# The seam between layer 0 and layer 1 of a perceiver kernel: late batches' steps placed at other points of the vector, GpSimd and tensor programs

**Trace summary.** One profiled execution on the slowest core, in us unless ns is written; L12 is line 12 of the kernel. 1 busy time (PEld: TensorE's weight loads), 2 busy tenths in 40 slices (PEclk: granted clock), 3 DMA queues, 4 the chain that ended last, 5 costly groups with the idle time before them and its releaser, 6 DMA issues.

```text
span 441.7 us, 11649 instructions
## 1 busy us (share of the span) xinstructions
PE 375.0 (85%) x4698; PEld 250.9 (57%) x4698; DVE 312.3 (71%) x733; ACT 255.4 (58%) x427; POOL 119.9 (27%) x214
## 2 busy tenths in 40 slices
PE   1989797856868888999999999899996877999997
PEld 0667566645425554555555555555553444899996
DVE  4447445684888779899999999898389897453321
ACT  1364427163115766777777887787745684534442
POOL 3241928376372101200000000000107557311000
PEclk9999989999557999999999999999998899999999
DMA  7989392842882333545544554443303000000000
GB/s 241 371 284 278 114 325 65 286 115 82 293 176 76 80 73 90 116 114 120 115 109 92 133 112 99 108 118 98 98 1 96 1 2 1 0 2 1 13 1 12
DMA packets 31093, 49.83 MB, mean 113 GB/s; under 512 B 6480, under 2 KB 20120, under 8 KB 29144
## 3 DMA queue, kind: packets, MB, share of 16 engines
q1 hardware_dynamic: 30480, 48.84, 39.9%
q10 hardware_dynamic: 432, 0.20, 0.5%
q0 software_dynamic: 128, 0.06, 0.1%
HBM read 36.97 MB, written 12.12 MB: 111 GB/s over the span
## 4 chain that ended last, share of the span: by engine, by line
PE 46%; DVE 30%; ACT 8%; issue 6%; POOL 4%; DMA 3%; SPq 2%; DVEq 0%; ACTq 0%; POOLq 0%
DVE tC L1526 19%; PE ps L2432 7%; PE ps L2415 6%; PE ps L1342 6%; PE ps L1295 4%; ACT arena L1505 4%; PE ps L371 3%; PE ps L1325 2%; PE ps L411 2%; PE ps L383 2%; PE ps L387 2%; DMA arena<-in_ctx_t 2%; SPq L1262 2%; DVE arena L721 1%; ACT arena L1466 1%
## 5 line engine op out<-in xcount | busy, mean ns | idle before, releaser
L1526 DVE TENSOR_REDUCE tC<-ps 128x1 f32<-128x512 f32 x256 | 161.2, 684 | 23.3 <-PE ps L1295 22.9
L1505 ACT ACTIVATE arena<-ps 128x1024 f32<-128x1024 f32 x128 | 129.5, 1023 | 35.1 <-PE ps L1325 31.9
L1342 PE MATMUL ps<-arena 128*9 128x128 f32 x2048 | 81.0, 276 | 7.1 <-ACT arena L1505 6.2
L1295 PE MATMUL ps<-arena 64*128 64x512 bf16 x256 | 65.2, 408 | 2.4 <-DVE tC L1526 1.2
L1342 PEld LDWEIGHTS ps<-arena 128*9 128x9 f32 x2048 | 43.5, 90 | 23.7 <-ACT arena L1505 11.6
L1325 PE MATMUL ps<-arena 64*128 64x128 bf16 x1024 | 56.1, 219 | 0.0
L1325 PEld LDWEIGHTS ps<-arena 64*128 64x128 bf16 x1024 | 40.3, 95 | 12.8 <-ACT arena L1505 1.3
L2465 ACT ACTIVATE arena<-ps,EC 128x256 f32<-128x256 f32 x64 | 26.0, 473 | 22.0 <-PE ps L2415 22.0
L1295 PEld LDWEIGHTS ps<-arena 64*128 64x128 bf16 x256 | 17.8, 93 | 36.3 <-issue 22.4
L1639 POOL TENSOR_TENSOR tC<-tC 128x4 bf16<-128x4 f32 x16 | 3.4, 210 | 122.9 <-DVE tC L1530 122.9
L2531 DVE SCALAR_TENSOR_TENSOR xN<-ps,small,xN 128x128 f32<-128x128 f32 x32 | 9.8, 347 | 31.2 <-PE ps L2432 31.1
(11 more groups left out here) (277 smaller groups left out, 561.1 us busy)
## 6 DMA issues: line engine op xcount, KB each, us to landing
k_parts_d<-arena SPq DMA_DIRECT2D x4, 1536.0 KB, 7.2
arena<-k_parts_d SPq DMA_DIRECT2D x32, 192.0 KB
v_units<-arena SPq DMA_DIRECT2D x4, 1152.0 KB, 9.6
arena<-v_units SPq DMA_DIRECT2D x16, 288.0 KB, 7.1
arena<-in_ctx_t SPq DMA_DIRECT2D x8, 512.0 KB, 6.5
arena<-in_ctx SPq DMA_DIRECT2D x8, 512.0 KB, 9.1
arena<-k_parts_d SPq DMA_DIRECT2D x32, 128.0 KB
arena<-in_w SPq DMA_DIRECT2D x16, 256.0 KB, 3.6
```

The source lines that it names most:

```text
L1295: pe.matmul(bank(ring_bank("chunk", c)), q_of(n, 0)[rows, g_, :], k_slot[u][rows, g_, k_ * BANK:(k_ + 1) * BANK], start=True, stop=True).t ...
L1342: m = pe.matmul(ps[32 * h_:32 * h_ + PV_COLS, 6 * BANK:6 * BANK + 128], v_slot[u][:, kt * HQ * PV_COLS + h_ * PV_COLS:kt * HQ * PV_COLS + ...
L1505: act.activation(p_ring[k2 % 4], ps[:, 2 * BANK * (k2 % 2):2 * BANK * (k2 % 2) + 2 * BANK], ACT.Exp).then_inc(sem("exp1"), 1)
L1526: v.tensor_reduce(chunk_max[n % 2][:, at:at + 1], bank(ring_bank("chunk", c)), AX.X, ALU.max, negate=True).then_inc(sem("max_taken"), 1)
```

**Starting point.**

| what | value |
|---|---|
| profiled execution, time | 443.57 us |
| its span | 441.7 us |
| PE, VectorE, ScalarE, GpSimd busy | 85%, 71%, 58%, 27% |
| 107 to 111 us: PE, VectorE, GpSimd busy; granted clock | 1.10, 3.08, 0.54 us of 4.00; 0.94 |
| 111 to 120 us: the same | 8.31, 7.76, 2.29 us of 9.00; 0.50 |
| 120 to 133 us: the same | 8.17, 10.71, 9.33 us of 13.00; 0.50 |
| 133 to 140 us: the same | 6.65, 5.34, 1.72 us of 7.00; 0.66 |
| maximum of a chunk (L1526, VectorE) | 684 ns, 256 times |
| power for the heads (L966, GpSimd, 128x32) | 5454 ns, 4 times |

**Computes.**

```python
x = x + _L0_xattn_ref(_layernorm(x), ctx_1024, ctx_1024, mask_1xSxS2_ff0, ...)   # "x0_new"
x = x + _L0_attn_ref(_layernorm(x), gain, w_q, w_k, w_v, w_o)                    # steps a_*, "x1_new"
x = x + _L0_ffn_ref(_layernorm(x), W_r, W_k, W_v, mu_r, mu_k)                    # steps f_*, "x2_new"
x = x + _L1_xattn_ref(_layernorm(x), ctx_1024, ctx_1024, mask_Bx1x1xS2_fk0, ...) # steps q_*, rows/cols/values chunks
x = x + _L1_attn_ref(_layernorm(x), ...)
x = x + _L1_ffn_ref(_layernorm(x), ...)

# in _L0_attn_ref, q and k are normalized head by head:
w = jnp.sqrt(jnp.sum(jnp.square(x), axis=axis, keepdims=True))
w = EPS + w / np.sqrt(red)
return x / w
# in _L0_ffn_ref:
r = sigmoid(einsum(xr, W_r)); k = einsum(xk, W_k)
out = r * einsum(square(relu(k)), W_v)
```

**Patch.**

- In the passes of layer 0, batch a_'s sums for the feed-forward norm stand right behind batch i_'s sums on VectorE, and its norm ahead of the second masking; GpSimd takes its root ahead of the query parts.
- The power of the head norms is two instructions of 128x16 in place of one of 128x32, and VectorE waits for both. In layer 1's opening the root of batch 2's query norm stands between the two.
- In the last pass batch 1's value product stands one context group sooner on PE, and VectorE finishes batch 1's feed-forward part (f_out) ahead of the head scaling of batch 2; the masking and shift of batch 2's channel scores stand there too.
- In layer 1's opening batch 3's sums and norm, batch 2's probabilities and batch 1's query norm stand ahead of the first maximum on VectorE, and the remaining steps stand one to three chunks sooner on PE and VectorE, most of them two.

```diff
--- before.py
+++ after.py
@@ -69,7 +69,7 @@
             "a_in_pe": [("a_t", 1), ("a_qkv", 1)],
             "a_pe": [("a_scores", 1), ("a_mo", 1), ("a_out", 1)],
             "a_act": [("a_T", 1), ("a_sq", 1), ("a_vT", 1), ("a_exp", 1), ("a_mo_sb", 1)],
-            "a_pool": [("a_ln_rstd", 1), ("a_headn", 1)],
+            "a_pool": [("a_ln_rstd", 1), ("a_headn", 2)],
             "f_dve": [("f_ln_stats", 1), ("f_ln_mv", 1), ("f_ln_ve", 1), ("f_ln_xh", 1), ("f_mix", 2), ("f_out", 1),
                       ("x2_new", 1), ("q_ln_stats", 1), ("q_ln_mv", 1), ("q_ln_ve", 1), ("q_ln_xh", 1)],
             "f_pe": [("f_t", 1), ("f_rk", 1), ("f_v", 1), ("q_t", 1), ("q1", 1)],
@@ -529,8 +529,10 @@
                 context_pe(pe, i_, 0)
                 if i_ + 1 < B:
                     scores_pe(pe, i_ + 1, 0)
+                elif f_ >= 0:
+                    f_value_pe(pe, f_)
                 context_pe(pe, i_, 1)
-                if f_ >= 0:
+                if i_ + 1 < B and f_ >= 0:
                     f_value_pe(pe, f_)
                 if a_ >= 0 and i_ + 1 < B:
                     a_scores_pe(pe, a_)
@@ -773,7 +775,7 @@
 
         def a_scaled_dve(v, b):
 
-            v.wait_ge(*at("a_headn", b))
+            v.wait_ge(*at("a_headn", b, 2))
             v.tensor_scalar(head_w, head_n, 1.0 / math.sqrt(HD), EPS_W, ALU.mult, ALU.add).then_inc(line("a_headw"), 1)
             v.wait_ge(*at("a_headw", b))
             v.reciprocal(head_r, head_w).then_inc(line("a_headr"), 1)
@@ -934,20 +936,20 @@
                     if a_ >= 0:
                         a_out_dve(v, a_)
                     a_sums_dve(v, i_)
+                    if a_ >= 0:
+                        f_sums_dve(v, a_)
                     key_rest_dve(v, i_ + 1, 0)
                     a_norm_dve(v, i_)
                     if f_ >= 0:
                         values_dve(v, i_ + 1, 1)
                         key_rest_dve(v, i_ + 1, 1)
+                    if a_ >= 0:
+                        ln_norm_dve(v, "f_ln", a_)
                     masked_dve(v, i_ + 1, 1)
                     shift_dve(v, i_ + 1)
-                    if a_ >= 0:
-                        f_sums_dve(v, a_)
                     if f_ < 0:
                         values_dve(v, i_ + 1, 1)
                         key_rest_dve(v, i_ + 1, 1)
-                    if a_ >= 0:
-                        ln_norm_dve(v, "f_ln", a_)
                     values_dve(v, i_ + 1, 2)
                     key_rest_dve(v, i_ + 1, 2)
                     a_heads_dve(v, i_)
@@ -956,14 +958,17 @@
                     if a_ >= 0:
                         f_mix_dve(v, a_)
                 else:
+                    f_out_dve(v, f_)
                     a_scaled_dve(v, a_)
+                    a_shift_dve(v, a_)
                     finish0_dve(v, i_)
 
 
-        def a_root_pool(g, b):
-
+        def a_root_pool(g, b, side):
+
+            at_ = slice(16 * side, 16 * side + 16)
             g.wait_ge(*at("a_headsq", b))
-            g.tensor_tensor(head_n, head_sq, half, ALU.pow).then_inc(line("a_headn"), 1)
+            g.tensor_tensor(head_n[:, at_], head_sq[:, at_], half[:, at_], ALU.pow).then_inc(line("a_headn"), 1)
 
         def f_mix_pool(g, b):
             g.wait_ge(*at("f_T", b))
@@ -1015,16 +1020,17 @@
                         ln_root_pool(g, "q_ln", f_)
                         out_bias_pool(g, f_)
                     ln_root_pool(g, "a_ln", i_)
+                    if a_ >= 0:
+                        ln_root_pool(g, "f_ln", a_)
                     if f_ >= 0:
                         q_bias_pool(g)
                         q_parts_pool(g, f_)
-                    if a_ >= 0:
-                        ln_root_pool(g, "f_ln", a_)
                     key_third_pool(g, i_ + 1, 0)
                     key_third_pool(g, i_ + 1, 1)
                     if a_ >= 0:
                         f_mix_pool(g, a_)
-                    a_root_pool(g, i_)
+                    a_root_pool(g, i_, 0)
+                    a_root_pool(g, i_, 1)
                     key_third_pool(g, i_ + 1, 2)
                     key_third_pool(g, i_ + 1, 3)
 
@@ -1406,27 +1412,27 @@
                 rows_chunk(pe, c)
                 if c == CHUNKS + 5:
                     turn_max_pe(pe, 0)
+                if c == 0:
+                    a_mix_pe(pe, 2)
+                if c == 1:
+                    a_turn_pe(pe, 3)
                 if c == 2:
-                    a_mix_pe(pe, 2)
+                    a_out_pe(pe, 2)
                 if c == 3:
-                    a_turn_pe(pe, 3)
+                    a_project_pe(pe, 3)
                 if c == 4:
-                    a_out_pe(pe, 2)
+                    q_turn_pe(pe, 1)
                 if c == 5:
-                    a_project_pe(pe, 3)
+                    q_project_pe(pe, 1)
                 if c == 6:
-                    q_turn_pe(pe, 1)
-                if c == 7:
-                    q_project_pe(pe, 1)
+                    f_turn_pe(pe, 2)
                 if c == 8:
-                    f_turn_pe(pe, 2)
+                    f_gates_pe(pe, 2)
                 if c == 10:
-                    f_gates_pe(pe, 2)
-                if c == 12:
                     f_value_pe(pe, 2)
+                if c == 13:
+                    q_turn_pe(pe, 2)
                 if c == 15:
-                    q_turn_pe(pe, 2)
-                if c == 17:
                     q_project_pe(pe, 2)
             for N in range(ALL_STEPS):
                 n, k2 = N // GROUPS, N % GROUPS
@@ -1559,32 +1565,26 @@
                 ln_norm_dve(v, "q_ln", LATE)
 
         def x1_dve(v):
+            a_sums_dve(v, 3)
+            a_probs_dve(v, 2)
+            a_norm_dve(v, 3)
+            ln_norm_dve(v, "q_ln", 1)
             for c in range(AHEAD):
                 max_chunk(v, c)
-                if c == 0:
-                    a_shift_dve(v, 2)
-                    a_sums_dve(v, 3)
                 if c == 1:
-                    a_probs_dve(v, 2)
-                    a_norm_dve(v, 3)
-                if c == 2:
-                    f_out_dve(v, 1)
-                if c == 4:
-                    ln_norm_dve(v, "q_ln", 1)
-                if c == 5:
                     a_out_dve(v, 2)
                     f_sums_dve(v, 2)
+                if c == 3:
+                    a_heads_dve(v, 3)
+                if c == 4:
+                    ln_norm_dve(v, "f_ln", 2)
                 if c == 6:
-                    a_heads_dve(v, 3)
-                if c == 7:
-                    ln_norm_dve(v, "f_ln", 2)
-                if c == 9:
                     f_mix_dve(v, 2)
-                if c == 13:
+                if c == 10:
                     f_out_dve(v, 2)
-                if c == 14:
+                if c == 12:
                     ln_norm_dve(v, "q_ln", 2)
-                if c == 17:
+                if c == 16:
                     a_scaled_dve(v, 3)
             for N in range(ALL_STEPS):
                 n, k2 = N // GROUPS, N % GROUPS
@@ -1613,13 +1613,14 @@
 
         def x1_pool(g):
 
+            ln_root_pool(g, "q_ln", 1)
             ln_root_pool(g, "a_ln", 3)
-            ln_root_pool(g, "q_ln", 1)
             out_bias_pool(g, 1)
             ln_root_pool(g, "f_ln", 2)
             f_mix_pool(g, 2)
-            a_root_pool(g, 3)
+            a_root_pool(g, 3, 0)
             ln_root_pool(g, "q_ln", 2)
+            a_root_pool(g, 3, 1)
             out_bias_pool(g, 2)
             q_parts_pool(g, 1)
             g.wait_ge(sem("m_zero"), 5)
```

**Effect.** The edit cost 0.74% of the run time.

The changed kernel took 445.78 us (median of 20 runs) against 442.94 us for the kernel before: a ratio of 1.0074, 95% interval 1.0052 to 1.0097. It is slower, by about 2.8 us at the medians, where 443.5 us and no change were forecast. A second set of 12 runs gave a ratio of 1.0024 (0.998 to 1.0069), so on that set alone a slowdown isn't shown. The profiled execution took 447.17 us, with a span of 445.3 us.

A forecast was written before the change was run, and what follows sets the result against it. No single engine bounds it: queries, transfers and score work meet at layer 1's first value product. The load adds 0.6 us, 1.0 us of compute gain is off the end path: 443.5 us, range 441.2 to 445.3.

The forecast's parts named there:

- all later issues of the transfer queue 0.6 us later: Layer 0, pass i_ = 2: batch 1's sums ahead of the key remainder delay queries, store, load and later issues about 0.6 us.
- the value load bounds how early the first value product can run: Layer 1's first value product: PE would wait for the load, seen at 135.18 us, so the compute gain is not collected.
- masking and the last exponential of layer 0 move back by roughly 1 us: Layer 0's compute: masking and the last exponential would come roughly 1 us later, set against gains in layer 1's opening.
- a second start of an estimated 0.4 us for batch 2: GpSimd's root for batch 2, 5.46 us once, would pay a second start, an estimated 0.4 us.
- the first exponential 0.5 to 1.5 us sooner: Layer 1's opening: chains starting two chunks sooner may bring the turn of the maxima and first exponential 0.5 to 1.5 us sooner.
- the fast side: Whole kernel: query store not delayed, loads landing earlier, compute gain coming through, giving 441.3 us; chance of over 0.5% faster 0.12.

**Why the prediction was wrong.**

The forecast was no change, 443.5 us in a range of 441.2 to 445.3 us. Measured were 445.78 us, a slowdown of 0.74% (0.52 to 0.97).

**The main cause.** Two parts of the change delay layer 0 by more than the new opening of layer 1 gives back.

- The reorder inside layer 0's passes (the sums for batch a_'s feed-forward norm ahead of the key remainder, its norm ahead of the second masking). Put alone into the kernel before, it took 445.85 us against 442.04, a ratio of 1.0065 (1.0022 to 1.0107). The last exponential of layer 0, and with it batch 2's head powers and batch 1's gated inputs, come later (92.79 to 95.19 us in the changed kernel). In all six traces with the reorder TensorE then waits 3.33 us for those inputs, in the five without it at most 1.14 us. The products behind the wait run in part at the lower clock of 1.2 GHz (granted 0.50 over 102 to 106 us in the changed kernel), and from batch 1's gate products to the one that completes batch 3's new x they take 7.40 to 8.75 us in place of 5.90 to 6.50.
- The power in two halves. The pair takes 5.81 us in place of 5.46, for each of batches 0, 1 and 2. GpSimd's next subtraction ends that much later, and VectorE's head scaling, which runs beside it, ends with it. From batch 0's new x to batch 1's it took 23.93 to 23.99 us in the six traces with halves, and 23.63 to 23.65 in four of the five without (the fifth took 21.98 us, at a higher clock). With the power whole again, and all else as changed, the kernel took 442.97 us against 442.04, 1.0021 (0.9993 to 1.005). On that chip the kernels with halves and the new opening measured 1.0056 to 1.0092. On the other chip two kernels without halves measured 0.9983 and 1.0006, and two with them 1.0024 and 1.0041.

With both undone the kernel is level with the one before: 0.9983 (0.9937 to 1.003). How the slowdown divides between the two is not shown, and they don't add up: with the reorder alone undone it was still 1.0067 (1.0029 to 1.0106), and several of these intervals overlap.

**Step by step.**

- The forecast put all later issues of the transfer queue 0.6 us later, for one insertion ahead of the key remainder. The size was right for one pass: the remainder starts 1.23 us behind the statistics in place of 0.62. But this pass began 1.34 us late. Of that, 0.34 us came from the half powers of batch 0, 0.67 us from the same insertion in the pass before and 0.35 us from the half powers of batch 1 (batch 1's new x to batch 2's took 24.15 us in the kernel before, 24.82 with the reorder alone, 25.17 with all of the change). The scaled queries came at 91.39 us in place of 89.45, and the value loads were issued 1.46 us later. So this term, the whole of the forecast's sum, was less than half of what was measured.
- It also held that the value load bounds how early the first value product can run, so that a gain in compute is not collected. This was right. With reorder and half powers undone the first exponential came 3.85 us sooner (counted from batch 0's new x), the product waited 3.94 us for the load, and 0.27 us were left. It is also why the new opening, good by itself, gains nothing in the time: without reorder, halves and the new output order it measured 1.0006 (0.996 to 1.0053).
- It let masking and the last exponential of layer 0 move back by roughly 1 us. This is the step that failed. Within its own pass that is the figure (2.40 less the 1.34 carried in), but the sum needed all passes, 2.40 us. And the forecast took the delay as it stood at ScalarE; it did not ask what TensorE does while it waits. TensorE idled for 3.33 us, ran its next products at the low clock, and batch 3's new x came 5.10 us later.
- It gave the power a second start of an estimated 0.4 us for batch 2. Measured were 0.35 us, but in each of the three passes.
- It had no term for batch 1's feed-forward output ahead of batch 2's head scaling. In the changed kernel the value product it needs came only at 106.18 us, behind the powers' end at 106.06, and the scaling started at 109.10, 3.0 us behind the powers. TensorE was still busy with the backlog and lost only 0.36 us by it. Swapping the two alone did not bring the time back (1.0056, 1.0021 to 1.0091).
- It had the first exponential 0.5 to 1.5 us sooner, and so the compute off the path. It came 2.34 us later, and the compute became the later of the two. The opening did gain: from batch 3's new x to the first exponential 25.09 us in place of 27.85. The 5.10 us lost in front of it were not in the sum.

Its time for the fast side, 441.3 us, doesn't quite add up: the largest gain that it names, 1.5 us, gives 441.4.

**What stays open.** That the halves cost by their place, the second one behind the root of batch 2's query norm, was tested: with both ahead of the root the maxima were turned at 134.59 us against 134.20, and the ratio was 1.0041 (1.0 to 1.0082). The trace shows no gain from the place. In the one pair of traces with like clock dips up to there that differ by halves alone, the first exponential is 1.88 us later with them; the 0.35 us of each pass explain about 1 us of it.

Why a kernel with halves and without the reorder takes as long as 1.0067 or 1.0092 is settled in part. Their traces put the first value product only 0.9 and 2.1 us behind the kernel before, and much of the rest goes with the clock. Over the 205 executions whose clock is on record the time falls by about 0.26 us for each 0.001 of mean granted clock (a straight line fitted with a level for each kernel and set), and those two averaged 0.941 and 0.939 where the kernel before had 0.949. Read at equal clock by that line, an estimate uncertain by 1.2 us for each kernel (1.7 us for the one at 1.0092), the reorder alone lies 1.7 us above the kernel before, those with reorder and halves 1.4 to 1.8 us, and halves without the reorder 1.1 and 1.6 us. The change with the power whole lies 0.4 us above it, and the two kernels with neither at 0.5 and -0.3 us. Whether the order of the work or chance put the clock where it was is not shown.

The Trainium skill, in "TensorE: Matmul & The Clock Gate", Part 1, has two states of the engine's clock and drops an idle engine to 1.2 GHz. The traces agree in the main: the gate products behind 3.33 us of waiting took 0.79 to 0.80 us in four kernels, against 0.49 us behind 1.14 us. But the same 3.33 us did not always cost them that: in the kernel with the scaling first they took 0.62 us, and in the second trace of the changed kernel 0.49 us, where the granted clock fell to 0.55 only behind them, over 102 to 104 us.

**What to carry to other kernels.**

When an instruction is moved ahead in a program that repeats for every batch, add its cost for each pass on the chain, not once, and do the same for an instruction that was split; then ask which engine waits for the result and whether its clock falls while it does. Before counting a gain in compute, look for the transfer that the next stage waits for: its lead over the compute is all that can be collected. Splitting an instruction so that something may slip between its halves pays a second start wherever nothing slips in; here nothing slipped in at any of layer 0's three powers. And a long wait on one engine need not be what holds the next step: VectorE stood 5.23 us at an output that cost TensorE 0.36 us.

**What was not expected of the hardware.**

A small VectorE instruction with one tensor input can last until GpSimd's work beside it ends. Batch 1's head scaling took 0.59 us in the kernel before and 1.21 us in the changed one, and ended with GpSimd's subtraction of the key thirds; the same instruction for batch 2, with no GpSimd work beside its start, took 0.17 us. The timeline of the changed kernel:

```profile
78.65 2.26 POOL L987 TENSOR_TENSOR arena<-arena 128x512 bf16<-128x512 f32 x2
...
79.74 1.21 DVE L779 TENSOR_SCALAR arena<-arena 128x32 f32<-128x32 f32 x1
```

It ends at 80.95 us, the two subtractions at 80.91. In the kernel before it ended at 79.62 us and they at 79.57. The Trainium skill says, in "GPSIMD Engine Reference", section 8, that GpSimd shares its SBUF interfaces with VectorE and contends with its two-port modes and with two SBUF inputs; these traces agree, with 1.04 us lost in one instruction of 0.17 us, and 1.20 us in place of 0.29 for an instruction with two SBUF inputs beside the same subtraction. Which case the head scaling, with its one input, falls under, no run here shows.

A head power of 16 columns took 2.92 us, of 32 columns 5.46 us, and a root of one column 0.54 us. The two head powers give about 0.16 us for a column, an estimate that fits the root, so that splitting saves nothing and costs 0.35 us.
